# Weighting the source-block one-hots on GpSimd in place of VectorE

**Trace summary.** How to read it: one execution, slowest core, us unless ns; L and a number is a source line. 1 busy time by engine, 2 the same in 40 slices (tenths; PEclk the granted TensorE clock), 3 DMA queues, 4 the chain that set the end, 5 groups by cost and what they waited for, 6 DMA issues and landing times.

```text
span 2669.4 us, 35615 instructions
## 1 busy us (share of the span) xinstructions
PE 1994.8 (75%) x11598; PEld 1189.3 (45%) x11598; DVE 2322.3 (87%) x3163; ACT 1512.7 (57%) x1412; POOL 1297.3 (49%) x1094
## 2 busy tenths in 40 slices
PE   5884787737877778777877773777877877787876
PEld 2333777734444444344444442444444444444444
DVE  9937999959988899798898972999999989999996
ACT  2330000017767777677667763777776767767773
POOL 2000000027766666566666603776676766666630
PEclk7555555559988999798898876899998989889997
DMA  4331000045555555455554525555554545555531
GB/s 145 99 93 25 2 1 1 2 146 177 158 155 163 161 156 160 144 161 163 153 151 147 159 68 176 167 156 163 155 162 142 157 131 159 158 151 153 148 106 41
DMA packets 259158, 341.23 MB, mean 128 GB/s; under 512 B 158769, under 2 KB 190873, under 8 KB 258969
## 3 DMA queue, kind: packets, MB, share of 16 engines
q1 hardware_dynamic: 124794, 232.26, 28.1%
q0 software_dynamic: 34560, 70.85, 10.3%
q10 hardware_dynamic: 99616, 35.79, 5.1%
HBM read 302.20 MB, written 36.55 MB: 127 GB/s over the span
## 4 chain that ended last, share of the span: by engine, by line
DVE 33%; PE 27%; issue 19%; ACT 8%; ACTq 7%; DMA 4%; DVEq 1%; SPq 1%
PE ps L759 11%; DVE d_acc L1309 10%; DVE t_sum L1296 9%; ACTq L876 5%; PE ps L782 5%; DVE pre L1325 4%; ACT oh L986 3%; DVE oh_s L1175 2%; DMA b_table<-ab_parts 2%; ACT tb L975 2%; PE ps L771 1%; DMA b_win<-b_table 1%; PE ps L570 1%; PE ps L658 1%; PE ps L650 1%
## 5 line engine op out<-in xcount | busy, mean ns | idle before, releaser
L536 POOL DMA_INDIRECT rows<-a_table,src_ix x1080 | 1282.5, 1188 | 1274.0 <-issue 833.0
L759 PE MATMUL ps<-oh,a_win 128*128 128x508 bf16 (+1 forms) x3822 | 981.5, 397 | 249.6 <-DVE t_sum L1296 157.5
L1296 DVE TENSOR_TENSOR t_sum<-ps,bt 128x1016 f32<-128x1016 f32 (+3 forms) x650 | 738.9, 1137 | 75.5 <-PE ps L759 54.8
L1309 DVE SCALAR_TENSOR_TENSOR d_acc<-t_sum,d_acc 128x1016 f32<-128x1016 f32 (+1 forms) x624 | 706.9, 1133 | 0.2
L759 PEld LDWEIGHTS ps<-oh,a_win 128*128 128x128 bf16 x3822 | 370.1, 107 | 715.4 <-issue 253.7
L975 ACT ACTIVATE tb<-tb,part 128x2032 bf16<-128x2032 bf16 (+3 forms) x338 | 606.7, 1796 | 15.0 <-DMA tb<-t_dram 14.9
L986 ACT ACTIVATE oh<-tb,part 128x2032 bf16<-128x2032 bf16 (+3 forms) x338 | 607.2, 1797 | 12.6 <-issue 8.5
L997 ACT ACTIVATE pre<-pre 128x384 f32<-128x384 f32 x360 | 186.6, 519 | 456.0 <-DVE pre L1325 417.1
L782 PEld LDWEIGHTS ps<-oh_e,pre 128*128 128x128 f32 x2160 | 315.1, 209 | 65.3 <-issue 26.4
L782 PE MATMUL ps<-oh_e,pre 128*128 128x42 f32 x2160 | 310.4, 290 | 20.3 <-ACT pre L997 11.5
L771 PE MATMUL ps<-b_win,oh_t 128*128 128x128 bf16 x1080 | 126.2, 229 | 198.8 <-DVE pre L1325 173.2
(11 more groups left out here) (154 smaller groups left out, 1553.4 us busy)
## 6 DMA issues: line engine op xcount, KB each, us to landing
tb<-t_dram SPq DMA_DIRECT2D x288, 508.0 KB
lrel_w<-lrel_dram SPq DMA_DIRECT2D x90, 384.0 KB
rows<-a_table,src_ix POOLq DMA_INDIRECT x1080
b_win<-b_table SPq DMA_DIRECT2D x360, 31.5 KB
ap_dram<-ab_parts ACTq DMA_DIRECT2D x50, 192.0 KB
a_win<-ap_dram SPq DMA_DIRECT2D x14, 672.0 KB, 14.4
b_table<-ab_parts ACTq DMA_DIRECT2D x100, 84.0 KB
a_table<-a_full ACTq DMA_DIRECT2D x50, 128.0 KB, 1.9
```

Of the source, the lines that this page charges most:

```text
L536: pool.indirect_dma_start(out=rows[:, n % ROW_SLOTS, t * FEAT:(t + 1) * FEAT], out_offset=None, in_=a_table[layer][:, :], in_offset=bass.I ...
L759: last = mm(dense_ps[:, 2 * (uu % 2) + i, 0:w], a_win[:, s, t, :], oh[:, gg % TB_SLOTS, at:at + w], start=(t == 0), stop=(t == PARTS - 1))
L1296: V.tensor_tensor(unit_cols(t_sum[:, uu % 2, :], n, w), dense_ps[:, b:b + n, 0:w], spread_cols(at_chunk(bt, c), n), ALU.add).then_inc(t_re ...
L1309: V.scalar_tensor_tensor(d_acc[:, 0:n * w], t_sum[:, uu % 2, 0:n * w], 0.0, d_acc[:, 0:n * w], ALU.max, ALU.add).then_inc(d_ready, 1)
```

**Old kernel.**

- median of three runs: 2670.34 us
- profiled execution, its own time: 2671.31 us
- its span: 2669.4 us
- VectorE busy: 2322.3 us (87%)
- TensorE busy (matmuls): 1994.8 us (75%)
- ScalarE busy: 1512.7 us (57%)
- GpSimd busy: 1297.3 us (49%)
- table rounds, first to last multiplication by `val`: 246.0 to 555.9 us
- granted TensorE clock from 246 to 556 us: 0.50
- VectorE busy from 300 to 400 us: 94.33 us
- TensorE busy (matmuls) from 300 to 400 us: 78.48 us

**Reference program.**

```python
h = x @ W_enc.T + b_enc
for l in range(2):
    m = concat([h[row], h[col]], -1)
    m = relu(m @ Wm1[l].T + bm1[l]) @ Wm2[l].T + bm2[l]
    agg = segment_sum(m, col, num_segments=6250)
    upd = concat([h, agg], -1) @ Wu[l].T + bu[l]
    h = layer_norm(h + upd, gamma[l], beta[l])
return layernorm(x + h @ W_out.T + b_out)
```

**Patch.** GpSimd gets a loop over the 90 pairs. It waits until VectorE has made `oh_s` of the pair (`hot_made`), multiplies it by `val` in place, and counts `weighted` up. VectorE makes the three comparisons and reports the pair ready after the third. TensorE does the pack matmuls of a row and waits for `weighted` before the `t` matmuls.

```diff
@@ semaphores
+        hot_made, weighted = sem("hot_made"), sem("weighted")
@@ GpSimd
             pool.wait_ge(rep_ready, 1)
+
+            for i in range(NP):
+                t0 = i * 2 * ROW_TILES
+                n = min(2 * ROW_TILES, P.tiles - t0)
+                pool.wait_ge(hot_made, i + 1)
+                pool.tensor_tensor(oh_s[:, i % 2, 1:S + 1, 0:n], oh_s[:, i % 2, 1:S + 1, 0:n], spread_cols(val[:, t0:t0 + n], S), ALU.mult
+                                   ).then_inc(weighted, 1)
@@ TensorE, in pair(i), for each row r
                     if r % SEG == SEG - 1 or r == R - 1:
                         last.then_inc(pack_ready, 1)
+                    pe.wait_ge(weighted, i + 1)
                     if r >= 4:
                         pe.wait_ge(t_row_added, r - 3)
@@ VectorE, in pair(i)
                 hot = V.tensor_tensor(oh_s[:, q, 1:S + 1, 0:n], rep[:, 0:S, 0:n], spread_cols(s1[:, now], S), ALU.is_equal)
                 V.tensor_tensor(oh_d[:, q, :, 0:n], rep[:, 0:SPAN, 0:n], spread_cols(rel1[:, now], SPAN), ALU.is_equal)
-                steps[0] += 1
-                hot.then_inc(dve_step, 1)
-                V.tensor_tensor(oh_p[:, q, :, 0:n], rep[:, :, 0:n], spread_cols(place[:, now], 128), ALU.is_equal)
-                dve.wait_ge(dve_step, steps[0])
-                V.tensor_tensor(oh_s[:, q, 1:S + 1, 0:n], oh_s[:, q, 1:S + 1, 0:n], spread_cols(val[:, now], S), ALU.mult
+                hot.then_inc(hot_made, 1)
+                V.tensor_tensor(oh_p[:, q, :, 0:n], rep[:, :, 0:n], spread_cols(place[:, now], 128), ALU.is_equal
                                 ).then_inc(pair_ready, 1)
```

**Predicted.** VectorE was taken to bound the table stage at 3.29 us per round. Removal alone gives 2622 us, but mutual exclusion makes rounds of 4.0 to 4.4 us, adding 63 to 100 us: 2765 us, range 2618 to 2810 us.

**Effect.** Slower: a run takes 2.7% more time than it did.

The kernel takes 2740.8 us (median of 4 runs, 2739.58 to 2748.03) where the one before takes 2670.57 us (4 runs, one more than ahead of the prediction): a ratio of 1.027, 95% interval 1.0249 to 1.0291. It is 70.2 us slower. The profiled execution takes 2739.58 us, its span is 2737.7 us.

What follows compares the result with a forecast made beforehand.

Steps and rivals of the forecast that it cites:

- VectorE sets the pace: Table stage, 90 rounds: VectorE fills the 3.29 us round but for 0.2 us; TensorE waits 0.54 us for its multiplication.
- its multiplication lies wholly on the path: Each table round: taking the multiplication off VectorE frees 0.53 us, saving 48 us over 90 rounds, to 2622 us.
- VectorE would then need as much time as TensorE: Table round without VectorE's multiplication: VectorE needs 2.76 us, TensorE's own work is about 2.75 us.
- GpSimd's own duration does no harm: Table round: GpSimd's multiplication of 882 elements, 0.8 to 1.6 us, fits into a round of 2.76 us.
- The price of 1.6 us: GpSimd's multiplication per round: upper bound if its two inputs are read one after the other, at 0.91 ns per element.
- The two engines exclude each other: SBUF reads in the table stage: VectorE stands still for GpSimd's 1.6 us, rounds of 4.0 to 4.4 us; slower 0.70.
- how much of GpSimd's 1.6 us lies beside the additions: Table round: up to 0.4 us of GpSimd's time hides beside VectorE's two additions, which read PSUM.
- the end without overlap: Table round at 4.4 us, 1.1 us more, 100 us in all; the likeliest time was put at 2765 us.

**Why the prediction was right, and which term was mis-sized.**

The main cause of the slowdown is that GpSimd's reads from SBUF and VectorE's two-input instructions exclude each other. GpSimd's multiplication takes 1.60 us in each round, the stage loses 1.25 us of them on average (112.4 us over 90 rounds, see below), and the change had taken only 0.5 us off VectorE. With a fill of 1784 ns in its place, which reads nothing, VectorE's instructions kept their length and the kernel took 2622.69 us; a copy with one input from SBUF brought the slow rounds back, 2742.09 us against 2740.8 us for the change. No run varied VectorE's side; that its two-input instructions are the ones shut out is read from the trace of the change, where all 180 additions, with one input from SBUF and one from PSUM, kept 179 to 194 ns (178 to 195 before) though many run inside GpSimd's 1.60 us.

The time of the stage, from the first to the last of VectorE's additions in each trace, is a clean measure of the loop:

| kernel | first addition, us | last addition, us | stage, us |
|---|---|---|---|
| before | 249.3 | 559.5 | 310.2 |
| after | 252.6 | 630.5 | 377.9 |
| GpSimd only counts | 249.3 | 514.8 | 265.5 |
| GpSimd fills 2016 elements, no read | 251.6 | 517.1 | 265.5 |
| GpSimd copies 1836 elements, one input | 252.7 | 627.7 | 375.0 |
| GpSimd multiplies 24 of 49 columns | 252.3 | 560.7 | 308.4 |

- VectorE sets the pace, and its multiplication lies wholly on the path: right. With that multiplication gone and none on GpSimd, the stage was 310.2 - 265.5 = 44.7 us shorter; the forecast had 48 us (90 times 0.53). That VectorE would then need as much time as TensorE, 2.76 us per round, came out too: from 324 to 340 us, which holds only such rounds, TensorE's matmuls were busy for 15.96 of 16 us.
- GpSimd's own duration does no harm: right. The price of 1.6 us met the 1.60 us that the trace shows, but by luck: the forecast had bounded it between 0.8 and 1.6 us, by a cast with one input, and took the upper bound without a reason. Per element the multiplication did cost about twice a copy with one input (1.60 us for 882 elements, 1.58 us for 1836); why, no run shows. An instruction of 1784 ns without a read cost nothing: the stage kept its 265.5 us to the tenth.
- The two engines exclude each other: right, and this decided the sign. The comparison into `oh_p` went from 1345 to 2087 ns on average, that into `oh_s` from 604 to 1063 ns. Over 90 rounds that is 66.9 + 41.2 = 108.1 us, nearly all of the 377.9 - 265.5 = 112.4 us that GpSimd's multiplication adds to the stage. So -44.7 + 112.4 us, and 3.3 us by which the first addition comes later, make the 71.0 us by which the stage ends later.
- The mis-sized term is how much of GpSimd's 1.6 us lies beside the additions. The forecast allowed up to 0.4 us per round and so 63 to 100 us in all (60 to 96 us without its rounding of the rounds), and then set its likeliest time, 2765 us, at the end without overlap, for which it gave no reason. The trace shows two kinds of rounds. In one the multiplication begins right behind the comparison into `oh_p`: 1.60 us held, 1.06 us lost, 0.54 us hidden beside the two additions and the gap between them. In the other it begins ahead of that comparison, and 1.56 of 1.61 us are lost. Over the stage the loss is 112.4 / 90 = 1.25 us per round, so some 0.35 us are hidden, where 2765 us wants a loss of 1.59 us (0.53 plus 95/90) and nothing hidden. Hence 70 us in place of 95 us; the time was inside the forecast range of 2618 to 2810 us, in the lower half of its own sum.

The Trainium skill, "SBUF — State Buffer", section "Who interferes with whom", says that a VectorE instruction with two SBUF inputs contends with a GpSimd instruction that reads SBUF, and not with one that only writes. The trace agrees on both sides: 2.90 in place of 1.34 us beside the multiplication, 1345 ns beside the fill.

That the two exclude each other, and don't merely share a rate, is seen in the records: while VectorE goes first its comparison keeps 1.34 us to the hundredth, and all of the delay is GpSimd's; while GpSimd goes first its 1.61 us are as good as unchanged, and the delay is VectorE's, 2.90 us in place of 1.34.

**What to carry to other kernels.**

Before work goes from VectorE to GpSimd, look at what VectorE still runs beside it. If those are instructions with two inputs from SBUF, a GpSimd instruction that reads SBUF (a multiplication and a copy in bf16 were tried here) is not in parallel with them: it takes its own, longer time (1.60 us here for what VectorE did in 0.5 us) out of VectorE's stream, less what fits beside VectorE's additions from PSUM. With 24 of the 49 columns on GpSimd, 0.82 us, and the rest of the work left out, loss and gain just cancelled (2673.8 us against 2675.17 us before). A GpSimd fill, which only writes, came free.

In a profile such a loss doesn't show as idle time: compare the mean length of the same instruction before and after, and look in the timeline for records on the two engines that are stretched in turn.

**What the runs showed that was not expected.**

- The two engines took turns. In the kernel after, GpSimd's multiplication is issued 0.15 us (303.73 after 303.58) and 0.16 us (307.54 after 307.38) after the start of the `oh_d` comparison, yet VectorE's next comparison went first in one round and GpSimd in the other. The copy with one input and the half multiplication show the same two rounds in turn. What decides the turn stays open.
- The busy share hid the loss: VectorE shows 95.32 us busy of 100 in the slow kernel, 94.33 us before and 93.16 us in the one with no work on GpSimd, the fastest per round of the three.
- The busy share hid TensorE's limit too. With no work on GpSimd it was busy for 87.37 of the 100 us from 300 to 400 us, at the same granted clock of 0.50, and seems to have room. But 12.3 us of the rest are five gaps, the longest, 4.4 us, while VectorE computes nine `goods` instructions in a row. Between them, from 324 to 340 us, it was busy for 15.96 of 16 us. The round was the 2.76 us of VectorE's instructions and of TensorE's matmuls alike, so it seems that taking still more off VectorE would have won little in these rounds; that was not tried.
